# Moving context blocks of attention and the second turn of x in a one-core attention and expert-FFN kernel

## What was changed

The order of the steps, nothing of the computation. TensorE's block of probabilities 5 is turned behind unit 10's up instead of unit 11's gate; context blocks 5 and 6 come behind unit 11's gate with block 4, ahead of the projection of tile 0. VectorE does both copies of probabilities first, `ctx_norm(0)` behind them, and `hidden_low(8)` and the statistics of tile 0 behind the first add of attention. `turn_x(1)` goes from behind unit 9's down product to between unit 13's gate and up; ScalarE scales rows of tiles 1 and 2 ahead of unit 13's silu. The combine weights are turned one product later (ahead of unit 16's up instead of its gate).

```diff
@@ ScalarE
+                if m == NCH - 1:
+                    scale_rows([1, 2], 3)
                 silu(m)
...
                 if m == NCH - 1:
-                    scale_rows([1, 2], 3)
                     xT_high(1)
@@ VectorE
                         if step == "turn_probs":
                             probT_copy(n)
                             if n == 5:
-                                hidden_low(EXP_UNIT)
+                                ctx_norm(0)
...
-                        if step == "context" and n in (2, 5, 6):
-                            ctx_norm((2, 5, 6).index(n))
-                            if n == 6:
+                        if step == "context" and n in (5, 6):
+                            ctx_norm((5, 6).index(n) + 1)
+                        if step == "project":
+                            add_attention(n)
+                            if n == 0:
+                                hidden_low(EXP_UNIT)
                                 norm_stats([0], 0)
                                 centre([0], 5)
-                        if step == "project":
-                            add_attention(n)
@@ TensorE
                     elif m:
                         gate(m)
+                    if i == TURN_X_AT:
+                        turn_x(1)
...
                 if m == NCH - 1:
                     down(NCH - 5)
-                    turn_x(1)
                     turn_xr()
                     down(NCH - 4)
@@ tables
-COMB_AT = [5, 2 * NCH + 4]
+TURN_X_AT = 2 * NCH - 2
+COMB_AT = [5, 2 * NCH + 5]
...
-    21: [("turn_probs", 4), ("context", 3)],
-    22: [("turn_probs", 5), ("context", 4), ("project", 0)],
-    23: [("context", 5), ("context", 6), ("down", NCH - 7)],
+    21: [("turn_probs", 4), ("context", 3), ("turn_probs", 5)],
+    22: [("context", 4), ("context", 5), ("context", 6), ("project", 0)],
+    23: [("down", NCH - 7)],
     24: [("project", 1), ("project", 2)],
```

## The program it belongs to

```python
def attention(x, ctx):                     # 16 heads of width 8, rope, window of 64 keys
    q, k, v = x @ q_w.T + q_b, ctx @ k_w.T + k_b, ctx @ v_w.T + v_b
    e = exp(scores - max(scores)); probs = e / e.sum(-1)
    return (probs @ v) @ o_w.T + o_b

def ffn(x):                                # 8 experts of 176, top 2, and a shared one of 352
    s = softmax(x @ gate_w.T); topw, topi = top_k(s, 2)
    combine = scatter(topi, 2.5 * topw / (topw.sum(-1) + 1e-20))
    y = sum_e combine[:, e] * ((silu(x @ w_gate[e]) * (x @ w_up[e])) @ w_down[e])
    return y + (silu(x @ sw_gate) * (x @ sw_up)) @ sw_down

x = x + attention(layernorm(x), ctx)
x = x + ffn(layernorm(x))
```

## Baseline

| | us |
|---|---|
| median of 3 runs | 92.82 (92.81 to 93.2) |
| profiled execution | 92.96 |
| its span in the profile | 91.2 |
| TensorE matmul busy | 84.5 (93%) |
| VectorE busy | 78.4 (86%) |
| GpSimd busy | 57.6 (63%) |
| ScalarE busy | 56.5 (62%) |

### Profiler output for the unedited kernel

One profiled execution on the slowest core, in us unless ns is written; L12 is line 12 of the kernel. 1 busy time (PEld: TensorE's weight loads), 2 busy tenths in 40 slices (PEclk: granted clock), 3 DMA queues, 4 the chain that ended last, 5 costly groups with the idle time before them and its releaser, 6 DMA issues.

```text
span 91.2 us, 1595 instructions
## 1 busy us (share of the span) xinstructions
PE 84.5 (93%) x504; PEld 61.3 (67%) x504; DVE 78.4 (86%) x166; ACT 56.5 (62%) x110; POOL 57.6 (63%) x55
## 2 busy tenths in 40 slices
PE   4998999999998999999969999899999999999960
PEld 1375767858664886776736768587788867887750
DVE  4395899999999996999999978898939799998970
ACT  0644998896577999328427386997244474458600
POOL 0305199587996999798937892000079998699300
PEclk9999999999999999999999999999999999999999
DMA  2999992049850000000000000001898200000003
GB/s 60 310 289 403 416 408 101 7 108 329 358 228 27 0 0 0 0 7 0 0 0 7 0 4 0 0 4 53 305 407 297 95 0 0 7 0 0 0 0 115
DMA packets 4056, 9.90 MB, mean 109 GB/s; under 512 B 576, under 2 KB 2368, under 8 KB 3792
## 3 DMA queue, kind: packets, MB, share of 16 engines
q1 hardware_dynamic: 3184, 8.75, 27.1%
q10 hardware_dynamic: 864, 1.05, 3.4%
HBM read 9.25 MB, written 0.56 MB: 108 GB/s over the span
## 4 chain that ended last, share of the span: by engine, by line
PE 58%; DVE 22%; DMA 6%; issue 5%; POOL 3%; SPq 1%; ACT 1%; DVEq 1%; POOLq 0%
PE bank L911 10%; PE bank L870 8%; PE bank L872 8%; PE bank L871 7%; DMA xob<-x_tiles 6%; PE bank L918 5%; DVE hid_lo L733 4%; DVE raw L726 4%; DVE rden L695 3%; PE trio L872 2%; PE trio L871 2%; PE trio L870 2%; POOL hid L369 1%; DVE probT L688 1%; DVE stats L576 1%
## 5 line engine op out<-in xcount | busy, mean ns | idle before, releaser
L369 POOL TENSOR_TENSOR hid<-raw,spread 128x512 f32<-128x512 f32 x22 | 34.5, 1587 | 14.5 <-DMA spread<-comb_rows 11.9
L733 DVE TENSOR_TENSOR hid_lo<-hid,hid_hi 128x512 fp32r<-128x512 f32 (+1 forms) x27 | 27.5, 1020 | 0.1
L337 POOL TENSOR_TENSOR w_lo<-w,w_hi 128x384 fp32r<-128x384 f32 x14 | 15.4, 1102 | 4.5 <-ACT w_hi L422 4.5
L726 DVE TENSOR_TENSOR raw<-sg,bank 128x512 f32<-128x512 f32 x22 | 15.0, 681 | 2.9 <-ACT sg L470 1.5
L872 PE MATMUL bank<-xT_hi,w_lo 128*128 128x512 f32 (+1 forms) x44 | 17.5, 397 | 0.0
L871 PE MATMUL bank<-xT_lo,w_hi 128*128 128x512 f32 (+1 forms) x44 | 17.4, 396 | 0.0
L870 PE MATMUL bank<-xT_hi,w_hi 128*128 128x512 f32 (+1 forms) x42 | 17.2, 409 | 0.0
L470 ACT ACTIVATE sg<-bank 128x512 f32<-128x512 f32 (+1 forms) x18 | 10.7, 594 | 10.4 <-PE bank L872 10.4
L477 ACT CAST hid_hi<-hid 128x512 fp32r<-128x512 f32 (+1 forms) x27 | 16.5, 614 | 0.8 <-POOL hid L369 0.8
L911 PE MATMUL bank<-hid_hi,w_hi 128*128 128x512 f32 (+1 forms) x26 | 10.7, 412 | 0.0
L918 PE MATMUL bank<-hid_lo,w_hi 128*128 128x512 f32 (+1 forms) x26 | 10.5, 402 | 0.0
(11 more groups left out here) (194 smaller groups left out, 144.0 us busy)
## 6 DMA issues: line engine op xcount, KB each, us to landing
spread<-comb_rows SPq DMA_DIRECT2D x2, 1024.0 KB, 8.0
w<-wall SPq DMA_DIRECT2D x2, 768.0 KB, 9.0
spread<-comb_rows SPq DMA_DIRECT2D x2, 768.0 KB, 5.5
spread<-comb_rows SPq DMA_DIRECT2D x4, 256.0 KB, 3.7
w<-wall SPq DMA_DIRECT2D x1, 576.0 KB, 7.7
xob<-x_tiles SPq DMA_DIRECT2D x2, 192.0 KB, 4.2
w<-wall SPq DMA_DIRECT2D x1, 384.0 KB, 6.6
outT<-xrT SPq DMA_DIRECT2D x3, 128.0 KB, 6.0
```

What stands on the lines that cost most here:

```text
L337: nc.gpsimd.tensor_tensor(w_lo[:, c, :], w[:, c, :], w_hi[:, c, :].bitcast(F32), ALU.subtract).then_inc(w_lo_ready, 1)
L369: nc.gpsimd.tensor_tensor(hid[:, m % 4, :], raw[:, m % RAW, :], spread[:, min(c - NSH, E), :], ALU.mult).then_inc(scaled, 1)
L726: nc.vector.tensor_tensor(dst, sg[0:wc, m % 3, :], up_ps[m % 2][0:wc, :], ALU.mult).then_inc(prod_done, 1)
L733: nc.vector.tensor_tensor(hid_lo[0:wc, m % 4, :], hid[0:wc, m % 4, :], hid_hi[0:wc, m % 4, :].bitcast(F32), ALU.subtract).then_inc(lo_done, 1)
```

## Expected

TensorE, VectorE and the chain from attention to the router were taken as about equally tight; 1.41 us of products less 0.33 us (comb wait) and 0.1 us (earlier rows) gave 0.98 us on 92.82: 93.8 us, range 92.5 to 94.8.

## Measured

Change in run time: +3.0%.

| | before | after |
|---|---|---|
| median, us | 92.81 (92.08 to 93.2, 4 runs) | 96.43 (95.15 to 97.49, 4 runs) |
| profiled execution, us | 92.96 | 96.93 |
| its span, us | 91.2 | 95.1 |
| TensorE matmul busy, us | 84.5 (93%) | 85.9 (90%) |
| VectorE busy, us | 78.4 (86%) | 78.7 (83%) |

The change made the kernel slower: the ratio is 1.0303, with a 95% interval of 1.0174 to 1.0432, about 2.8 us. It goes by the two runs of the changed kernel whose mean granted clock was 1.0 and 0.993 (95.92 and 95.15 us); the other two had 0.981 and took 96.93 and 97.49 us, and the profiled execution is one of those.

The account below looks back on a forecast made before the run.

Parts of the forecast that it names:

- Reordering attention's blocks and VectorE's copies removes TensorE's 0.89 us wait and gains nothing at the end: Before the output projections: TensorE's 0.89 us wait largely goes, but TensorE only comes earlier to the turn of x.
- The scaled rows come 0.1 us earlier: At the second turn of x: rows between 0.7 us earlier and 0.2 us later, 0.1 us earlier likeliest.
- 1.41 us of products (unit 13's up, unit 9's down) are added behind the turn: Between the turn's end and the second half's first products: 1.41 us added by products that filled TensorE before.
- Turning the combine weights one product later saves 0.33 us, and TensorE is then without gaps nearly to the end: At the router's later step, one gate product on: saves the 0.33 us wait for comb; TensorE's shift is the end's.
- up to 0.6 us: After the router: the combine weights leave up to 0.6 us later against TensorE.
- some tenths: At the end: what later combine weights could add to the forecast of 93.8 us.
- TensorE's idle time at the turn costs nothing but what stands behind it: At the second turn of x: only the 1.41 us of products behind the turn counted as cost, none for the clock.
- The way to a faster kernel that the prediction named: GpSimd's splits off both doubled subtractions: VectorE gains 1.4 us, scaled rows that much earlier, 92.5 us; faster given 0.22.

Follow-up runs that it names:

- the first part alone: Kernel before with only attention's context blocks and VectorE's order changed, second turn of x, row scaling and combine weights' turn as before: ratio 1.0014 to before.

## Looking back

### Why the prediction was wrong

The main cause of the measured loss is where the second turn of x stands. TensorE works in order, and the turn needs rows that VectorE, GpSimd and ScalarE finish at a fixed time; put ahead of unit 13's up product and unit 9's down product, it makes TensorE wait 2.7 us and leaves 1.4 us of products to do behind it. With that alone counted (full clock through products of zeros in the wait, and the combine weights turned where they were before) the kernel is slower by 1.56% (interval 0.88% to 2.24%), about 1.45 us, half of the 2.8 us measured; this counts the new order of attention's blocks too, which costs nothing at full clock (0.14%, interval -0.39% to 0.67%). With the combine weights' later turn as well, still with the zeros in the wait, it is slower by 2.06% (1.42% to 2.70%), about 1.9 us. The 0.9 us from there to 2.8 us lie within the intervals, and what causes them is not shown. The clock can be little of them: the 2.8 us go by executions with a mean clock of 1.0 and 0.993, which by an estimate from 0.7% of 93.4 us is nothing in the one and about 0.65 us in the other. The clock weighs in the executions at a lower mean clock, and so in the median of 96.43 us. The prediction had two steps wrong: it took the combine weights' later turn for a gain, and it left the clock out.

- **Reordering attention's blocks and VectorE's copies removes TensorE's 0.89 us wait and gains nothing at the end: right.** With this part alone the ratio to before is 1.0014 (0.9961 to 1.0067), and TensorE waits 1.67 us for the scaled rows instead of 0.22 us. That holds at full clock: five of its ten executions had a mean clock of 0.946 to 0.982, against two of 13 of the kernel before on that chip, and with them the median is 94.14 us against 93.47 us. Where the clock fell in them is not shown.
- **The scaled rows come 0.1 us earlier: nearly right.** They came 0.46 us later in the profiled execution, of which 0.41 us are a later start of the whole; 0.05 us later is left. Of two subtractions slowed beside GpSimd, one took 0.69 instead of 1.37 us, but the other, which was the one moved to free it, took 1.48 instead of 1.38 us, and VectorE got a new idle 0.49 us ahead of its copy of the sixth block of probabilities.
- **1.41 us of products (unit 13's up, unit 9's down) are added behind the turn: right.** From the last two transposes to the second half's first product it is 1.60 us before and 3.00 us with the change at full clock, 1.40 us more.
- **Turning the combine weights one product later saves 0.33 us, and TensorE is then without gaps nearly to the end: wrong, and this is the step that fails at full clock.** The wait of 0.33 us for the combine weights does go. But the prediction let the weights' way to the experts go with "up to 0.6 us" and "some tenths" outside its sum. ScalarE's copy of the turned weights follows the turn's place in the program, behind unit 16's silu, so it came 4.37 us later where TensorE's stream came 2.90 us later; then a store, a spread by DMA, GpSimd, ScalarE and VectorE follow, and TensorE waits 0.83 us for unit 16's low part. This one move made in the kernel before costs 0.85% (0.49% to 1.20%), about 0.8 us, instead of saving 0.33 us. In the changed kernel with its wait filled, taking it back shortens the part of the trace behind the turn of x by 0.36 us.
- **TensorE's idle time at the turn costs nothing but what stands behind it: missed.** The prediction priced 2.7 us of waiting at the work behind it, at full speed. In the profiled execution the granted clock falls to 0.56 of full over the 3.9 us from 53.5 us, mostly its lower level of 1.2 GHz, and products of 512 columns take 0.63 us instead of 0.39 us. With products of zeros in the wait the clock stays at 1.0 there and the same instructions take 3.00 instead of 4.58 us: 1.58 us. The Trainium skill, "TensorE: Matmul & The Clock Gate", section "What's actually happening", says that the clock is set by how busy the engine has been recently; the two traces, alike but for the zeros, agree. How much it costs differs by execution: the changed kernel took 95.1 to 98.3 us in eight, those at the lowest mean clocks (0.964, 0.965) the longest, with a second fall early in the one of them that was traced.

The sum of the forecast, 0.98 us (1.41 - 0.33 - 0.1), had one right term, the 1.41 us. Between the profiled executions of the two kernels, of which the changed one had its clock fall, it is 1.40 us of products, 0.66 us for the combine weights and the other waits, where the forecast had a gain of 0.33 us, 1.43 us of clock in the profiled execution, and 0.46 us ahead of the turn: 3.95 us, where TensorE's first product into the last half bank came at 90.76 instead of 86.81 us. The way to a faster kernel that the prediction named, VectorE gaining 1.4 us by losing both slowed subtractions, did not happen: one of the two stayed slow.

### What to carry to other kernels

Do not move a step that waits for other engines ahead of work that needs nothing from them: in an engine that works in order, that work is what hides the wait, and time won earlier is only waited out (here 1.67 us with the first part alone). Where a turned or copied result feeds a long chain by DMA, price its issue by where the copy on the second engine lands, not by the turn; a step moved by one product here came 1.13 us later there. And count an idle time of TensorE like the 2.7 us here as a possible fall of its clock: look at the granted clock behind it in more than one execution.

### What the runs showed of the hardware

- The fall of the clock is not the same in each execution of one program. In all three traces in which the wait inside the turn was 2.7 us, the granted clock fell behind it (0.50 over whole microseconds); yet of the eight executions of the changed kernel three had a mean clock of 0.993 or more (95.13 to 95.92 us). In the trace with a wait of 1.67 us at the same place it stayed at 1.0. Over all executions, a mean clock of 0.982 or less came in 9 of 12 of the kernels with the wait of 2.7 us (the changed kernel, and it with the combine weights turned earlier), in 5 of 10 with 1.67 us, in 2 of 8 with the wait filled, and in 4 of 36 with 0.22 us (the kernel before, and it with the combine weights turned later). A mean does not tell where the clock fell.
- The early wait for the attention weights differs from execution to execution too: 0.7 us in one trace of the changed kernel, with the clock at 1.00 behind it, and 1.96 us in another, with 0.50 from 8 to 10 us. This second fall comes on top and lies outside of the change. With an early wait of 1.07 us, in the trace with the wait at the turn filled, the clock stayed at 1.00.
- VectorE's 128x512 float32 subtraction from two operands in SBUF takes 0.69 us alone, and where it starts with a GpSimd tensor operation under way 1.37 to 1.48 us around attention's end (up to 1.77 us later, in the kernel before at 72.52 us). Which starts first matters: at 52.56 us of the kernel after it starts 0.16 us ahead of GpSimd's product and takes 0.69 us, and GpSimd's takes 1.66 us instead of the 1.29 us of the one at 45.40 us. The Trainium skill, "GPSIMD Engine Reference", section "Specifications", has the two share their SBUF interfaces, with contention for instructions with two SBUF inputs; the two durations agree. Moving one behind the first add of attention did not remove its contention: it started 0.07 us behind GpSimd's next operation (46.71 against 46.64 us).
